# Shared experts' hidden activations and down-projection weights kept in fp32, routing split into halves, another loop order in the routed down-projection

## What was changed

- The hidden block of a shared expert is written once, in fp32, and the down-projection is one fp32 matmul for each 128 tokens and chunk, with fp32 weights that are loaded straight into the places where the fp16 high and low parts had been. VectorE's subtraction is gone for the shared experts, and their weights are no longer scaled and split (the fp16 parts of the routed experts stay).
- Routing is done in portions of 16 and 16 tiles. The scatters run as four quarters of 8 tiles, and the token numbers are rewritten by quarter.
- The first shared expert's up-projection and the first routing move ahead of the last two attention units on TensorE. The second layernorm of pairs 4 and 5 moves behind the attention on GpSimd and between the gelus on ScalarE. GpSimd's last four additions move to VectorE.
- On VectorE the adding of the shared results is placed between the steps of routing: that of pairs 4 to 7 stands behind the rewriting of the token numbers of the third and fourth quarter.
- In the routed down-projection the loops over chunks and over the two halves of a tile are exchanged.

```diff
-PORTIONS = ((0, TILES - 2 * TP), (TILES - 2 * TP, TILES))
-WEIGHT_PARTS = ((0, 4), (4, 6), (6, NE), (0, 6), (6, NE))
-WEIGHT_UNITS = ((), ((3, 0),), ((3, 1),), ((3, 2),), ((3, 3),), ((3, 4), (3, 5)), ((4, 0), (4, 1)), ((4, 2), (4, 3)))
+PORTIONS = ((0, TILES // 2), (TILES // 2, TILES))
+QUARTERS = 4
+QT = TILES // QUARTERS
+WEIGHT_PARTS = ((0, 4), (4, 6), (6, NE), (SHARED, 6), (6, NE))
+WEIGHT_UNITS = ((), ((3, 0),), ((3, 1),), ((3, 2),), ((3, 3),), ((4, 0),), ((4, 1),), ((4, 2), (4, 3)))
...
                  hid[:],
-                 xs_flat[:, 10 * D:10 * D + 6 * 2 * F].bitcast(F32).rearrange("p (e n) -> p e n", n=F),
+                 xs_flat[:, 10 * D:10 * D + 4 * 2 * F].bitcast(F32).rearrange("p (e n) -> p e n", n=F),
...
+        wproj_shared = [w[:, 0:SHARED].rearrange("p e n -> p (e n)").bitcast(F32) for w in (wprojH, wprojL)]
+        hidden = [hid[:], E_flat[:, 4096:6144].rearrange("p (c n) -> p c n", c=FC)]
...
-        h32_ready, hlo_ready, gh32_ready, ghlo_ready = (
-            sem(n) for n in ("h32_ready", "hlo_ready", "gh32_ready", "ghlo_ready"))
+        gh32_ready, ghlo_ready = sem("gh32_ready"), sem("ghlo_ready")
         member_ready, rank_ready, slot_ready, token2_ready, table_ready = (
             sem(n) for n in ("member_ready", "rank_ready", "slot_ready", "token2_ready", "table_ready"))
-        scattered = [sem(f"scattered{i}") for i in range(2)]
+        scattered = [sem(f"scattered{i}") for i in range(QUARTERS)]
...
+            for e in range(SHARED):
+                sp.dma_start(wproj_shared[e], wproj_t[:, e]).then_inc(shared_loaded, 16)
...
                 rows = gathered[bass.ds(n + e * REGION, GT)]
                 sp.dma_start(rows.rearrange("(s p) r -> p s r", p=P), padding).then_inc(padded, 16)
             sp.wait_ge(padded, 16 * (EXPERTS + 1))
-            for portion, (lo, hi) in enumerate(PORTIONS):
-                sp.wait_ge(scattered[portion], 16 * 2 * (hi - lo))
+            for quarter in range(QUARTERS):
+                sp.wait_ge(scattered[quarter], 16 * 2 * QT)
 
             def load_tile(j, k, n):
                 if n is not None:
...
                     if n < 2:
                         for part, e in WEIGHT_UNITS[4 * n + k]:
                             low_part(part, e)
-                    if k == 1 and n:
+                    if k == 1 and 0 < n < PAIRS // 2 - 1:
                         inverse_deviation(n - 1)
                 if 0 < n < PAIRS // 2 - 1:
                     ffn_inputs(2 * n - 2, 0)
...
             for n in range(PAIRS // 2):
                 four_units(n)
 
-            def add_norm(pair, j):
-
-                xv = X[:, pair].rearrange("p b c d -> p (b c) d")
-                g.tensor_tensor(xv, xv, xn[:, j], ALU.add).then_inc(late_added, 1)
-
-            for j in range(2):
-                pool.wait_ge(hi_ready, LATE + j + 1)
-                add_norm(LATE + j, j)
+            inverse_deviation(PAIRS // 2 - 2)
             pool.wait_ge(raw_ready, UNITS)
             g.memset(padding, 0.0).then_inc(padding_ready, 1)
             pool.wait_ge(padding_ready, 1)
...
-                    if k == 0:
-                        pool.wait_ge(slot_ready, portion + 1)
-                    else:
-                        if portion:
-                            for j in range(2):
-                                pool.wait_ge(late_ready, 3 + j)
-                                add_norm(PAIRS - 2 + j, j)
-                        pool.wait_ge(token2_ready, portion + 1)
-                    for i in range(lo, hi):
-                        g.indirect_dma_start(
-                            out=gathered, out_offset=bass.IndirectOffsetOnAxis(ap=slot[:, k, i:i + 1], axis=0),
-                            in_=xs[:, i, :], in_offset=None, bounds_check=EXPERTS * REGION - 1,
-                            oob_is_err=False).then_inc(scattered[portion], 16)
+            def scatter(quarter, k):
+                for i in range(QT * quarter, QT * quarter + QT):
+                    g.indirect_dma_start(
+                        out=gathered, out_offset=bass.IndirectOffsetOnAxis(ap=slot[:, k, i:i + 1], axis=0),
+                        in_=xs[:, i, :], in_offset=None, bounds_check=EXPERTS * REGION - 1,
+                        oob_is_err=False).then_inc(scattered[quarter], 16)
+
+            for portion in range(2):
+                pool.wait_ge(slot_ready, portion + 1)
+                for half in range(2):
+                    scatter(2 * portion + half, 0)
+                for half in range(2):
+                    pool.wait_ge(token2_ready, 2 * portion + half + 1)
+                    scatter(2 * portion + half, 1)
 
             def results_out(i, k):
 
...
                     if k == 3 and not last:
                         spread_v(0, 2 * n + 2)
                 if second:
-                    act.wait_ge(low_ready[3], 6)
-                if not first:
+                    act.wait_ge(low_ready[3], 4)
+                if not (first or last):
                     second_norm(n - 1, 0, not second)
 
 
...
-
-            def gelus(i, e, again, x2_pair=None):
-                if again:
+            def gelu(i, e, c, again):
+                if again and c == 0:
                     act.wait_ge(dn_ready, i - 1)
+                act.wait_ge(up_ready, i * FC + c + 1)
+                s.activation(hidden[e][:, c], up_ps[c], ACT.Gelu, scale=1.0 / W_SCALE).then_inc(h_ready, 1)
+
+            def gelus(i, e, again):
                 for c in range(FC):
-                    if c == FC - 1 and x2_pair:
-                        copy_x2(x2_pair)
-                    act.wait_ge(up_ready, i * FC + c + 1)
-                    if again or e:
-                        act.wait_ge(hlo_ready, i * FC + c - 3)
-                    s.activation(hid[:, c], up_ps[c], ACT.Gelu, scale=1.0 / W_SCALE).then_inc(h32_ready, 1)
-                    s.activation(hidH[:, e, c], up_ps[c], ACT.Gelu, scale=1.0 / W_SCALE).then_inc(h_ready, 1)
+                    gelu(i, e, c, again)
 
             def sigmoid_exps(portion):
                 lo, hi = PORTIONS[portion]
                 act.wait_ge(rneed, 2 * portion + 2)
                 s.activation(rt[:, 1:3, lo:hi], rt[:, 1:3, lo:hi], ACT.Exp, scale=-1.0).then_inc(rexp, 1)
 
+            gelus(0, 0, False)
             act.wait_ge(y_ready, UNITS - 3)
             copy_o(UNITS - 2, 0)
-            for pair in (LATE, LATE + 1):
-                copy_x2(pair)
             sigmoid_exps(0)
             act.wait_ge(y_ready, UNITS - 2)
             copy_o(UNITS - 1, 1)
-            for i in range(2):
-                gelus(i, i, False)
-            for i in range(2):
-                gelus(2 + i, i, True, x2_pair=PAIRS - 2 + i)
-            gelus(4, 0, True)
-            sigmoid_exps(1)
-            gelus(5, 1, True)
+            for c in range(FC):
+                if c == FC - 1:
+                    for j in range(2):
+                        second_norm(PAIRS // 2 - 2, j, True)
+                gelu(1, 1, c, False)
+            for i in range(2, 4):
+                for c in range(FC):
+                    if c == FC - 1:
+                        copy_x2(LATE + i - 2)
+                    gelu(i, i % 2, c, True)
+            for c in range(FC):
+                if c == FC - 1:
+                    copy_x2(PAIRS - 2)
+                gelu(4, 0, c, True)
+            for c in range(FC):
+                if c == 2:
+                    copy_x2(PAIRS - 1)
+                if c == FC - 1:
+                    sigmoid_exps(1)
+                gelu(5, 1, c, True)
             with act.Fori(3, PAIRS - 1) as n:
...
             act.wait_ge(dn_ready, SHARED * PAIRS)
...
+                xv = X[:, pair].rearrange("p b c d -> p (b c) d")
+                v.tensor_tensor(xv, xv, xn[:, j], ALU.add).then_inc(late_added, 1)
+
             add_attention(UNITS - 3, 1, PAIRS - 2)
-            for j in range(2):
-                dve.wait_ge(hi_ready, LATE + j + 1)
-                late_low(LATE + j, j)
-            add_attention(UNITS - 2, 0, PAIRS - 1)
 
             def add_shared(pair, j):
...
                     dve.wait_ge(late_added, pair - LATE + 1)
                 dve.wait_ge(dn_ready, SHARED * pair + SHARED)
                 xv = X[:, pair].rearrange("p b c d -> p (b c d)")
-                v.scalar_tensor_tensor(xv, dn_ps[j], 1.0 / W_SCALE, xv, ALU.mult, ALU.add).then_inc(acc_done, 1)
-
-            def low_hidden(i, c):
-
-                dve.wait_ge(h_ready, i * FC + c + 1)
-                dve.wait_ge(h32_ready, i * FC + c + 1)
-                if i > 1:
-                    dve.wait_ge(dn_ready, i - 1)
-                v.tensor_tensor(hidL[:, i % 2, c], hid[:, c], hidH[:, i % 2, c], ALU.subtract
-                                ).then_inc(hlo_ready, 1)
-
+                v.tensor_tensor(xv, dn_ps[j], xv, ALU.add).then_inc(acc_done, 1)
 
             steps = [2]
 
...
-            def choose(portion, i=None):
-
-
-                def low(c):
```

(193 more changed lines are left out.)

1 line of the change is left out of this document (removed).

## The program it belongs to

```python
x = x + xattn(layernorm(x), ctx, ctx)      # softmax over the heads: softmax(scores, axis=1)
n = layernorm(x)                            # (16, 256, 128) -> 4096 tokens
raw = einsum('bsd,ed->bse', n, centroids)   # 8 experts
routing_scores = sigmoid(raw)
_, top_idx = top_k(sigmoid(raw + routing_bias), 2)
top_w = softmax(take_along_axis(routing_scores, top_idx, axis=-1), axis=-1)
combine = sum(one_hot(top_idx, 8) * top_w[..., None], axis=-2)
h_sh = gelu(einsum('bsd,nfd->bsnf', n, Wfc_sh))       # 2 shared experts, F = 512
shared_out = einsum('bsnf,ndf->bsd', h_sh, Wproj_sh)
h_r = gelu(einsum('bsd,efd->bsef', n, Wfc_r))         # 8 routed experts, F = 512
routed_out = einsum("bsed,bse->bsd", einsum("bsef,edf->bsed", h_r, Wproj_r), combine)
out = x + n + shared_out + routed_out        # for the block: x + (n + shared_out + routed_out)
```

## Where the time went without the edit

| | |
|---|---|
| time before, median of 3 runs | 418.51 us (418.13 to 420.17) |
| time of the profiled execution | 420.4 us |
| its span | 418.6 us |
| PE (matmul) busy | 319.7 us, 76%, 4084 instructions |
| PEld (weight load) busy | 246.5 us, 59% |
| DVE (VectorE) busy | 312.5 us, 75%, 628 instructions |
| ACT (ScalarE) busy | 281.3 us, 67%, 530 instructions |
| POOL (GpSimd) busy | 270.3 us, 65%, 274 instructions |
| mean granted TensorE clock | 0.912 |
| chain that ended last | PE 48%, DVE 25%, issue 10%, ACT 6%, DMA 5%, POOL 3% |

### Profiler output for the unedited kernel

The page is one execution under the profiler, slowest core; times in us unless marked ns, Lnnn a source line. Parts: engine busy times, 40 slices in busy tenths (PEclk is TensorE's granted clock), DMA queues, the critical chain, the costliest instruction groups (busy, mean ns, idle before and its releaser), DMA issues.

```text
span 418.6 us, 11952 instructions
## 1 busy us (share of the span) xinstructions
PE 319.7 (76%) x4084; PEld 246.5 (59%) x4085; DVE 312.5 (75%) x628; ACT 281.3 (67%) x530; POOL 270.3 (65%) x274
## 2 busy tenths in 40 slices
PE   5774887566785486799976999599999999999300
PEld 1462555434463373576643766489898998999200
DVE  4789999989989949966689575357666676767267
ACT  2869898586775834678863879167676766776165
POOL 6345886899877940777677755227777676777600
PEclk9999899898879666989998999879999999999955
DMA  8954444200000000111111610222323232331097
GB/s 263 315 177 185 132 123 127 78 0 2 2 2 2 2 2 0 40 53 47 46 51 56 159 31 32 71 59 77 91 79 90 73 88 70 87 83 56 10 350 252
DMA packets 28892, 36.17 MB, mean 86 GB/s; under 512 B 4900, under 2 KB 23975, under 8 KB 28336
## 3 DMA queue, kind: packets, MB, share of 16 engines
q1 hardware_dynamic: 24304, 27.13, 20.9%
q0 software_dynamic: 4544, 8.44, 6.3%
HBM read 21.74 MB, written 14.72 MB: 87 GB/s over the span
## 4 chain that ended last, share of the span: by engine, by line
PE 48%; DVE 25%; issue 10%; ACT 6%; DMA 5%; POOL 3%; SPq 1%; DVEq 0%; POOLq 0%; ACTq 0%
DVE Z L881 5%; PE banks L1519 4%; PE banks L1518 4%; PE banks L1504 4%; PE banks L1505 4%; PE banks L1506 4%; PE banks L1520 4%; DVE Mx L876 3%; PE banks L1436 3%; DVE E L955 2%; PE banks L1438 2%; PE banks L1440 2%; PE banks L1485 2%; PE banks L1420 2%; PE banks L1421 2%
## 5 line engine op out<-in xcount | busy, mean ns | idle before, releaser
L505 POOL DMA_INDIRECT results<-E,qRep x78 | 86.4, 1108 | 45.0 <-issue 26.5
L495 POOL DMA_INDIRECT gathered<-xs,slot x64 | 66.6, 1040 | 44.0 <-issue 18.6
L1172 DVE TENSOR_TENSOR E<-hid,E 128x512 f16<-128x512 f32 x78 | 54.1, 693 | 38.7 <-ACT E L748 35.7
L425 POOL TENSOR_TENSOR E<-E,rZ 128x1024 f32<-128x1024 f32 x32 | 68.4, 2159 | 13.4 <-DVE rZ L884 13.4
L746 ACT ACTIVATE hid<-banks 128x512 f32<-128x512 f32 x78 | 46.8, 600 | 44.7 <-PE banks L1506 25.4
L955 DVE TENSOR_TENSOR E<-hid,E 128x512 f16<-128x512 f32 x64 | 46.0, 731 | 17.0 <-ACT E L709 16.2
L708 ACT ACTIVATE hid<-banks 128x512 f32<-128x512 f32 x64 | 38.7, 605 | 29.2 <-PE banks L1422 28.3
L1436 PE MATMUL banks<-wprojL,E 128*128 128x128 f16 x256 | 48.0, 224 | 13.2 <-DVE E L955 13.1
L1518 PE MATMUL banks<-wprojL,E 128*128 x312 | 56.3, 219 | 1.8 <-issue 0.9
L1520 PE MATMUL banks<-wprojH,E 128*128 x312 | 55.8, 219 | 0.0
L1519 PE MATMUL banks<-wprojH,E 128*128 x312 | 55.8, 219 | 0.0
(11 more groups left out here) (206 smaller groups left out, 827.2 us busy)
## 6 DMA issues: line engine op xcount, KB each, us to landing
qRep<-gathered SPq DMA_DIRECT2D x39, 129.0 KB, 2.3
qRep<-q_rows SPq DMA_DIRECT2D x32, 128.0 KB, 2.5
qRep<-results SPq DMA_DIRECT2D x8, 512.0 KB, 6.7
X<-in_x SPq DMA_DIRECT2D x4, 512.0 KB, 6.7
q_rows<-qRep SPq DMA_DIRECT2D x8, 256.0 KB, 2.2
out<-X SPq DMA_DIRECT2D x8, 256.0 KB, 3.6
xs<-in_wproj_t SPq DMA_DIRECT2D x1, 1536.0 KB, 7.3
results<-E,qRep POOLq DMA_INDIRECT x78
```

What stands on the lines that cost most here:

```text
L425: g.tensor_tensor(heads, heads, rZ[:, k % 2, :].unsqueeze(1).unsqueeze(3).broadcast_to([P, HH // 2, P, 2]), ALU.mult).then_inc(attn_ready, 1)
L495: g.indirect_dma_start(out=gathered, out_offset=bass.IndirectOffsetOnAxis(ap=slot[:, k, i:i + 1], axis=0), in_=xs[:, i, :], in_offset=None ...
L505: g.indirect_dma_start(out=results, out_offset=bass.IndirectOffsetOnAxis(ap=xg[:, k, h, 2 * D:ROW].bitcast(I32), axis=0), in_=yg[:, k, h, ...
```

## Expected

The prediction took shared experts on TensorE and scatters on GpSimd as joint bounds, both ending earlier; routed tiles start at 252 instead of 270.4 us, the routed stage unchanged: 418.5 - 18.5 = 400 us, 394 to 408 in 8 of 10 cases.

## Measured

Faster: a run takes 4.2% less time than it did.

| | before | after |
|---|---|---|
| median | 418.8 us (416.83 to 420.64, 10 runs) | 401.41 us (400.12 to 402.81, 10 runs) |
| ratio, with its 95% interval | | 0.9581 (0.9559 to 0.9603) |
| profiled execution, span | 418.6 us | 398.5 us |
| mean granted TensorE clock | 0.912 | 0.944 |

What follows compares the result with a forecast made beforehand.

Steps and rivals of the forecast that it cites:

- main term: Shared experts on TensorE: a chunk falls from 1.31 to about 1.12 us, 64 chunks from 84 to 72 us.
- a clause: VectorE's subtractions and ScalarE's second gelu leave the loop, so stalls between them and routing shrink too; no size given.
- The fp32 product: Shared down-projection on TensorE: eight fp32 matmuls read in 1.11 us, about 0.12 us each; a chunk's four make 0.48.
- the length of the routed stage: Routed experts on TensorE: same matmuls in another order, so the stage keeps its length.
- The scatters as the bound: GpSimd: 64 scatters at 1.33 us need 85 us; first at 160 us, end at about 246 instead of 264.7.
- the second portion's slots: Routing for the scatters: these slots are needed by 203 us and estimated at 198 us.
- The additions behind the token numbers: VectorE adds pairs 4 to 7 only at about 227 us; TensorE's last 16 chunks (18 us) end at 245 to 249.

Runs made afterwards that it cites:

- the cheap kernel: Kernel after, with the shared experts' hidden block written once in fp16 and three fp16 products using routed experts' weights: 395.65 us, ratio 0.9417.

## Looking back

### Why the prediction was right in its sum and wrong in its main term

**The outcome.** The forecast was 400 us (394 to 408); measured were 401.4 us, a ratio of 0.9581 (0.9559 to 0.9603). The sum held; one of its terms had the wrong sign.

**The main cause.** The time came from taking the fp16 split off the path between ScalarE, VectorE and TensorE, not from a cheaper product. The prediction named this in a clause and gave it no number. With the second gelu and VectorE's subtraction taken out of the kernel before, the order and twelve fp16 matmuls a chunk kept (they multiply one fp16 hidden block by routed experts' weights; the low part and the right weights are left out), the kernel took 407.1 us against 418.6, ratio 0.9711 (0.9682 to 0.9741). Its shared stage, from the first down product on, took 85.0 us instead of 101.3: TensorE's waits there fell from 11.3 to 1.4 us, and the granted clock rose from 0.95 to 1.00. With fp32 alone in the old order the kernel took 408.0 us. With the new order and loops alone and the split kept it took 419.7 us, ratio 1.0005 (0.9978 to 1.0033): nothing. Both together take 401.4 us. So the split's removal is 11 of the 17.4 us by itself, and the last 6.6 us (408.0 to 401.4) come from the new order and loops. The exchange of the loops shortens the routed stage by 2.3 us with the split too; the order pays only once the split is gone. With the split kept, TensorE waited 23.5 us for the subtraction in the new order, against 13.1 in the old one and none after, and the shared stage ended 2.9 us later than before. That kernel kept the first gelus behind the attention, and another way of placing the subtractions was not tried; nor was it tried apart how much is the second gelu and how much the subtraction.

**The fp32 product: the step that failed.** The prediction read eight fp32 matmuls in 1.11 us, took 0.12 us for one product, and let a chunk fall from 1.31 to 1.12 us. The program makes four products there, and the trace writes two records for each. One product of 128x128 takes 0.89 / 4 = 0.22 us, four times the 0.67 / 12 = 0.056 us of an fp16 one, and a chunk rose to 1.54 us: 64 chunks cost about 14 us more (64 times 0.22), where 12 us less were forecast. The Trainium skill, "FP8 and Floating Point Precision", section "TensorE Precision Notes", says that true FP32 takes four passes through the array; by that rule an estimate from the fp16 row is 4 x 0.056 = 0.22 us, and the trace agrees. The rule would have caught the miscount: three fp16 products against one fp32 product is three passes against four.

**Why the sum held all the same.** The forecast put the shared stage's end at 245 to 249 us, the last scatter's at 246 us, the second routed tile on TensorE at 252 instead of 270.4 us, and kept the length of the routed stage behind it. That tile came at 253.7 us, behind TensorE and not behind the scatters, and from it to the last routed matmul it took 117.7 instead of 121.4 us. So the nearness of the number is in part luck: the longer chunks were made good by an earlier start, shorter waits and a higher clock that the forecast had not priced. The ledger over the two profiled spans, taken on TensorE up to the last routed matmul (391.8 and 371.3 us, 20.5 us apart; the medians differ by 17.4):

- The shared stage ends at 252.2 instead of 265.3 us: 13.1 us. Its first down product comes 17.0 us earlier (147.1 against 164.0; 1.8 us of that is a wait for VectorE in front of it), and from there the stage is 3.8 us longer (105.1 against 101.3). About 14 us of longer chunks are paid; the waits fall by 7.5 us, from 11.3 to 3.8 (3.0 of these are the wait for the ranks of the first tokens, which stood ahead of the first down product before); and the clock is at 0.50 for 3.4 us instead of about 10. At half the clock this last is worth about 3 us, by estimate.
- From there to the fourth routed tile: 7.4 instead of 12.4 us, 5.0 us. The scatters end at 240.4, so nothing is waited for, and the clock, which had been at 0.50 for the first tiles after 3.9 us of idleness, stays at 1.00. With fp32 alone in the old order this term is there in full (7.5 us).
- From there to the last routed matmul: 111.8 instead of 114.1 us, 2.3 us, by the exchange of the two loops. The prediction said that this stage keeps its length. With the loops alone put back it took 113.9 us; the time, 402.5 us, is within the noise of 401.4.

**The scatters as the bound.** The prediction had them end last, at 246 us, with the first at 160 us and the second portion's slots at 198 us. The first came at 156.5, the second portion's first at 199.3 (1.6 us of waiting), and they ended at 240.4 us. The reading was sound, but they do not set the end: TensorE does, 12 us later. They do as soon as the product is cheaper. In the old order with cheap products TensorE waited 11.9 us for them, and the time was 407.1 us, only 0.9 us below fp32 alone; in the new order with cheap products the shared stage ended at 246.0 us, TensorE waited 3.1 us for gathered tiles, and the time was 395.7 us. So the fp32 product costs about 6 us in the kernel as it is (5.8 by the medians; the cheap kernel's four runs lie between 393.0 and 397.3), and a cheaper one would bring no more than that unless the scatters end earlier too.

**The additions behind the token numbers.** That pairs 4 to 7 are added only after the third and fourth quarters' numbers was forecast to hold TensorE until 227 us. VectorE wrote the last of the numbers at 222.3 us and added pair 4 right behind; at 1.54 us a chunk TensorE came to pair 6, which needs that addition, at 230.0 us only, and did not wait. Its one wait for an addition, 0.8 us at 192 us, was for pair 1's, between the steps of routing. The last two pairs' 16 chunks then took 22.2 us, not 18, to 252.2 us. With the cheap product TensorE came to pair 6 earlier and waited 2.7 us for pair 4's addition. The mechanism was right and is hidden by the slower product.

**The early placement of the first routing.** With it alone put back behind the attention the first down product came 7.0 us later (154.1 us), but the 3.0 us wait for the ranks and the 3.4 us at a clock of 0.50 were gone; the shared stage ended 2.1 us later (254.3 us) and the time was 402.7 us, which the interval does not separate from 401.4. The rest of what the order gives, about 4 us at the end of the shared stage, was not divided further among the portions, the moved layernorm and the moved additions.

### What to carry to other kernels

A product that costs TensorE more can be the faster one when it takes two other engines out of the loop; price it against the waits in front of it, and look at what those engines will do with the time. Before a duration is divided by an "xN" of the profile, hold N against the number of instructions in the source: an fp32 matmul counts twice. When two parts of a change go together, run each alone: here one was worth 11 us, the other nothing, and both 17.

### What the runs showed of the hardware

- An fp32 matmul of 128x128 leaves two records with a weight load each, 0.11 us apiece, 0.22 us together at the full clock; the fp16 one takes 0.056 us.
- The order of two loops over the same 24 matmuls was worth 2.3 us in 36 tiles. The regular step between tiles is 2.87 us either way; the steps at the turns of the instruction loop differ (4.08 and 3.10 us against 3.78 and 2.98 in the first turn). There the first two matmuls of a new chunk start 0.11 to 0.18 us apart instead of 0.06 with the half outside, and only those of the first chunk do (0.11 us) with the chunk outside. All of them read a weight slice that is chosen by an expert number loaded at run time. Why using a slice twice in a row helps was not measured.
- The granted clock around TensorE's pauses: with a pause from 245.5 to 257.4 us it was 0.50 from 250 to 260 us and 0.69 in the next 5 us; after 3.9 us of pause it was 0.50 from 270 to 275 us; where the pause at this seam was 0.9 us it stayed at 1.00. In the shared stage of the kernel before, about 3.4 us at 0.50 came with each of the waits of 2.3 and 3.3 us but not with that of 2.1 us, and with the split gone, the order kept and fp16 products the whole stage ran at 1.00.
